# The last token block's chain rebuilt at the turn from layer to layer

**Profile.** How to read it: one execution, slowest core, us unless ns; L and a number is a source line. 1 busy time by engine, 2 the same in 40 slices (tenths; PEclk the granted TensorE clock), 3 DMA queues, 4 the chain that set the end, 5 groups by cost and what they waited for, 6 DMA issues and landing times.

```text
span 488.3 us, 17374 instructions; the slowest of 8 cores (482.9 to 488.3 us)
## 1 busy us (share of the span) xinstructions
PE 424.2 (87%) x6919; PEld 243.8 (50%) x6919; DVE 383.3 (78%) x1058; ACT 357.8 (73%) x989; POOL 221.9 (45%) x487
## 2 busy tenths in 40 slices
PE   6978998888998889998789998889998899979987
PEld 4623555523555523556424555434466344438876
DVE  5869985699984799885799875799974899985552
ACT  3679994599994599983699973699874799944341
POOL 4844566343565344565444465314475363551100
PEclk9989999999999999999999999999999999997999
DMA  4442500113000121000130000130021100000000
GB/s 92 140 132 65 194 9 12 27 26 82 3 15 9 26 61 45 3 18 9 28 84 18 3 19 11 27 97 3 3 85 34 26 15 3 3 1 2 1 11 12
DMA packets 26624, 17.78 MB, mean 36 GB/s; under 512 B 21784, under 2 KB 23204, under 8 KB 26160
## 3 DMA queue, kind: packets, MB, share of 16 engines
q1 hardware_dynamic: 26256, 16.61, 12.7%
q10 hardware_dynamic: 288, 0.07, 0.1%
HBM read 11.69 MB, written 0.26 MB: 24 GB/s over the span
## 4 chain that ended last, share of the span: by engine, by line
PE 25%; ACT 24%; DVE 21%; POOL 13%; issue 11%; DMA 3%; SPq 1%; ACTq 0%; POOLq 0%; DVEq 0%
ACT ex L907 21%; DVE negmax L661 13%; PE m L966 6%; POOL rstd L447 4%; PE mean L1098 2%; PE sc L1079 2%; PE sc L1137 2%; DMA row<-rows 2%; PE m L1137 2%; PE sc L1003 2%; DVE bn L601 1%; POOL rw L512 1%; PE m L1166 1%; PE sc L966 1%; POOL qf L483 1%
## 5 line engine op out<-in xcount | busy, mean ns | idle before, releaser
L907 ACT ACTIVATE ex<-sc,negmax 128x512 f32<-128x512 f32 x384 | 260.8, 727 | 19.3 <-DVE negmax L661 18.8
L661 DVE TENSOR_REDUCE negmax<-sc 128x1 f32<-128x512 f32 x384 | 244.6, 678 | 15.1 <-PE sc L1079 11.8
L1079 PE MATMUL sc<-kb,qb 96*32 96x512 bf16 x1536 | 137.0, 385 | 25.4 <-ACT ex L907 22.4
L1098 PE MATMUL mean<-ex,rw 128*32 128x512 f32 x768 | 101.2, 600 | 1.5 <-POOL rw L512 1.3
L1079 PEld LDWEIGHTS sc<-kb,qb 96*32 96x32 bf16 x1536 | 41.2, 95 | 106.6 <-ACT ex L907 88.0
L907 ACT ACTIVATION_READ_ACCUMULATOR ex<-sc,negmax 128x1 f32 x384 | 94.0, 245 | 0.0
L512 POOL TENSOR_TENSOR rw<-sel_sb,zinv 128x128 f32<-128x128 f32 x90 | 35.8, 398 | 122.7 <-DVE zinv L666 122.7
L447 POOL TENSOR_TENSOR rstd<-veps,nhalf 128x1 f32<-128x1 f32 x80 | 44.7, 560 | 82.0 <-DVE veps L610 81.6
L1021 PE MATMUL sc<-lay_sb 128*32 128x256 bf16 x460 | 27.1, 276 | 2.9 <-ACT ex L907 2.3
L859 ACT ACTIVATE kb<-m 96x512 bf16<-96x512 f32 x17 | 10.0, 590 | 26.0 <-PE m L1003 24.3
L1098 PEld LDWEIGHTS mean<-ex,rw 128*32 128x32 f32 x768 | 22.5, 110 | 11.9 <-POOL rw L512 4.2
(11 more groups left out here) (178 smaller groups left out, 709.1 us busy)
## 6 DMA issues: line engine op xcount, KB each, us to landing
qb<-qp SPq DMA_DIRECT2D x284, 16.0 KB
row<-rows SPq DMA_DIRECT2D x6, 448.0 KB, 6.1
fh_raw<-fh SPq DMA_DIRECT2D x2, 1024.0 KB, 6.1
w_sb<-w1t SPq DMA_DIRECT2D x6, 256.0 KB, 2.9
w_sb<-w2t SPq DMA_DIRECT2D x6, 256.0 KB, 3.7
g_sb<-gmat SPq DMA_DIRECT2D x1, 1024.0 KB, 7.2
wqk_sb<-wqk SPq DMA_DIRECT2D x1, 640.0 KB, 4.5
lay_sb<-lay SPq DMA_DIRECT2D x1, 576.0 KB, 5.8
```

Source lines behind the costliest of these rows:

```text
L661: nc.vector.tensor_reduce(negmax[:, s % RT:s % RT + 1], sc[s % NS][:, :], AX, ALU.max, negate=True).then_inc(max_ready, 1)
L907: nc.scalar.activation(ex[:, s % ET, :], sc[s % NS][:, :], ACT.Exp, bias=negmax[:, c:c + 1], accum_out=zsum[:, c:c + 1]).then_inc(exp_read ...
L1079: ins = nc.tensor.matmul(sc[s % NS][h * QS:h * QS + QS, :], qb[t % 2][:, h % 2, 2 * g + h // 2, q0:q0 + QS], kb[t % 2][:, 2 * g + h // 2, ...
L1098: ins = nc.tensor.matmul(mean[n * QS:(n + 1) * QS, :], rw[:, s % RT, :], ex[:, s % ET, :], start=(g == 0), stop=(g == NG - 1))
```

**Timings so far.**

| what | value |
|---|---|
| median time | 489.83 us (3 runs, 489.76 to 490.46) |
| span of the profiled execution, slowest core | 488.3 us (482.9 to 488.3 over the cores) |
| PE / PEld / DVE / ACT / POOL busy | 424.2 / 243.8 / 383.3 / 357.8 / 221.9 us |
| exponentials, ACT L907 | 384 of 727 ns |
| row maxima, DVE L661 | 384 of 678 ns |
| squareroot step of a norm, POOL L447 | 80 of 560 ns |

**Task.**

```
h = layernorm(x)                                     # 512 tokens x 128 features a core
for n in range(6):
    q, k = h @ wq.T + bq, h @ wk.T + bk              # 16 heads of 8 features
    w_avg = softmax(q k^T / sqrt(8)).mean(heads)     # 512 x 512
    sa = softmax(w_avg + rel) @ h
    h1 = LN(h + sa) * l1w + l1b
    h2 = LN(h1) * l2w + l2b
    ff = relu(h2 @ w1.T + b1) @ w2.T + b2            # 512 hidden
    h  = LN(h2 + ff) * l3w + l3b
x = x + h
x = x + gated_mlp(layernorm(x))                      # 128 -> 512 -> 512 -> 512 -> 128
```

**Change tried.**

- Every norm's epsilon is put into the statistics as a third group (count 0, mean 0, squares EPS * 128), so that the aggregation gives variance plus epsilon, and the DVE steps that added it and negated the mean are gone.
- For blocks 2 and 3 the residual h2 + b2 is made in turned form by ACT (h2r) and added by PE as the first product into the feed-forward's PSUM bank; the statistics and the third norm read that bank.
- The up product's bias comes ahead of the wait for the turned block; block 3's turned block is evicted by DVE in place of ACT.
- The keys of blocks 2 and 3 have their first bf16 part written by ACT straight from PSUM, the others made by DVE from PSUM.
- Block 3's keys are laid in three groups in three banks: 2 pairs of heads (evicted by ACT), 2 pairs (DVE) and 4 pairs (ACT), and the first scores wait for the groups that they need. The other blocks' two halves are laid one after the other (lay, lay_more).
- The last tile's weights are made apart from those of the three tiles ahead of it.
- All lags are new.

```diff
-    "sum_last": ("PE", 4.6, 4, 3.9, 3.4), "exp_mean": ("ACT", 6.3, 6.9, 6, 14.8), "turn_mean": ("PE", 7.7, 7.3, 7, 15.2),
-    "relative": ("DVE", 8.5, 10.1, 6.8, 7.8), "attend": ("PE", 11.5, 11, 11.3, 19), "residual": ("DVE", 13.4, 12.5, 12.7, 10.6),
-    "stats1": ("DVE", 14.2, 12.8, 13.1, 10.8), "aggr1": ("DVE", 14.3, 13.2, 13.1, 12.7),
...
-    "norm2": ("any", 22.6, 21.8, 22.5, 53.8), "token_bias": ("POOL", 23.5, 29.3, 36.6, 37.6),
-    "turn2": ("PE", 23.4, 23.3, 43.2, 43.7), "h2t": ("ACT", 24.2, 24.5, 46.3, 43.3), "up": ("PE", 24.9, 25.1, 48.1, 75.6),
...
-    "split_k": ("DVE", 50.1, 42.9, 109.6, 197.1), "split_q": ("POOL", 44, 103.4, 139.3, 167.2),
-    "lay": ("PE", 48.4, 72.8, 117.4, 250.9), "lay_low": ("ACT", 60.6, 69.6, 136.2, 246.5),
...
+    "sum_last": ("PE", 3.9, 3.8, 4.3, 3.7), "exp_mean": ("ACT", 6.1, 6.7, 6.3, 12.4), "turn_mean": ("PE", 6.9, 7.6, 6.9, 10.8),
+    "relative": ("DVE", 8.7, 8.6, 8.6, 13.8), "attend": ("PE", 11.7, 10.8, 9.9, 22.6), "residual": ("DVE", 13, 12.5, 11.6, 15),
+    "stats1": ("DVE", 14.2, 12.8, 12.6, 15.9), "aggr1": ("DVE", 16.1, 13.4, 13.5, 16.6), "weigh1": ("DVE", 13.5, 18.4),
...
+    "aggr2": ("DVE", 20.6, 20.9, 22.8, 41.6), "power2": ("POOL", 19.2, 20.1, 31, 29.6), "norm2": ("any", 20.2, 23.6, 24.1, 60.1),
+    "token_bias": ("POOL", 26.6, 25.9, 28.8, 31.6), "h2t_last": ("DVE", 64.2), "h2r": ("ACT", 51.1, 64.7), "lay_second": ("DVE", 236.4),
+    "lay_more": ("PE", 49.5, 68.1, 118.9, 107.7), "turn2": ("PE", 23.2, 23.6, 32.8, 59.7), "h2t": ("ACT", 24, 24.9, 50.1, 58.5),
+    "up": ("PE", 25.2, 25.5, 46, 66.2), "relu_low": ("ACT", 27.6, 27.4, 55.3, 78.4), "relu_high": ("ACT", 69.1),
+    "down": ("PE", 27, 30, 57.4, 83.6), "add": ("DVE", 29.2, 30.2, 23.3, 37.9), "stats3": ("DVE", 29.7, 30.9, 71.2, 121.6),
+    "aggr3": ("DVE", 32, 31.1, 73.9, 142.4), "weigh3": ("DVE", 78.7, 166.3), "power3": ("POOL", 30.8, 41.6, 53.3, 93.2),
+    "norm3": ("any", 32.8, 41.6, 79.1, 172.5), "turn3": ("PE", 36.1, 36.1, 78.3, 205.1), "h3t": ("ACT", 37.5, 48.2, 70.5, 168.8),
+    "project": ("PE", 37.4, 49.2, 94.1, 228.8), "kf": ("ACT", 43.5, 53.8, 94.4, 198), "qf": ("ACT", 38.4, 61.2, 105, 224.4),
...
+    "split_k": ("DVE", 43.4, 50.2, 97.6, 235.2), "split_q": ("POOL", 42.3, 98.5, 159.5, 186.6), "lay": ("PE", 47.2, 88.2, 134, 232.4),
+    "lay_low": ("ACT", 59.8, 79.1, 124.9, 247.5), "lay_high": ("ACT", 48.9, 74.6, 191.5, 263.1),
...
+        FOR_Q, FOR_K, LAY_LOW, LAY_HIGH, TURN2, DOWN, LAY_FIRST = range(7)
+        BANKS = (("m1", "m2", "m2", "m1", "m1", "m1"), ("sc0", "sc1", "sc2", "sc3", "sc2", "sc3", "m0"), ("mean", "m0", "m2", "m1"),
+                 ("sc0", "sc1", "sc2", "sc3", "m0", "m0"), ("m1", "m2", "sc0", "sc1", "m1", "m1"), ("m1", "m2", "m2", "m1", "sc2", "m1"))
 
         def banks_of(u, i):
             if u == 0:
                 return BANKS[1 if i % 2 else 2]
-            return BANKS[i == LAST]
+            if u == D:
+                return BANKS[3 if i == LAST else 0]
+            return BANKS[(0, 4, 5, 1)[i]]
...
-                gp.wait_ge(veps_ready[k], n + 1)
-                nc.gpsimd.tensor_tensor(rstd[:, k, i:i + 1], veps[:, k, i:i + 1], nhalf[:, :], ALU.pow).then_inc(rstd_ready[k], 1)
+                gp.wait_ge(mv_ready[k], n + 1)
+                nc.gpsimd.tensor_tensor(rstd[:, k, i:i + 1], mv[:, k, i, 1:2], nhalf[:, :], ALU.pow).then_inc(rstd_ready[k], 1)
...
+            nc.vector.memset(bn[:, :, :, 6:BN_EPS], 0.0).then_inc(eps_ready, 1)
+            nc.vector.memset(bn[:, :, :, BN_EPS:BN_EPS + 1], EPS * P).then_inc(eps_ready, 1)
...
-            def spread(k, i, n, eps, turned=True):
-
-                dve.wait_ge(mv_ready[k], n + 1)
-                nc.vector.tensor_scalar(veps[:, k, i:i + 1], mv[:, k, i, 1:2], eps, 0.0, ALU.add, ALU.add).then_inc(veps_ready[k], 1)
-                if turned:
-                    nc.vector.tensor_scalar(minus[:, k, i:i + 1], mv[:, k, i, 0:1], -1.0, 0.0, ALU.mult, ALU.add).then_inc(minus_ready[k], 1)
...
             def split_keys(u, i):
 
-                b = u * NT + i
-                done, before = k_parts(u, i, 0)
-                dve.wait_ge(kf_ready, b + 1)
-                wait_later(dve, lay_put, 2 * ((u - 1) * NT + i + 1))
-                full, parts = kf[:, i, :], kp[:, i, :, :]
-                nc.vector.tensor_copy(parts[:, 0, :], full).then_inc(done, 1)
-                dve.wait_ge(done, before + 1)
-                nc.vector.tensor_tensor(full, full, parts[:, 0, :], ALU.subtract).then_inc(done, 1)
-                dve.wait_ge(done, before + 2)
-                nc.vector.tensor_copy(parts[:, 1, :], full).then_inc(done, 1)
-                dve.wait_ge(done, before + 3)
-                nc.vector.tensor_tensor(parts[:, 2, :], full, parts[:, 1, :], ALU.subtract).then_inc(done, 1)
+                done = k_part[1]
+                made, bias = psum[banks_of(u, i)[FOR_K]][:, 0:P], col[:, u, C_BK:C_BK + 1]
+                rest, parts = kf[:, i, :], kp[:, i, :, :]
+                dve.wait_ge(*k_parts(u, i, 1))
+                nc.vector.scalar_tensor_tensor(parts[:, 1, :], made, bias, parts[:, 0, :], ALU.add, ALU.subtract).then_inc(done, 1)
+                nc.vector.scalar_tensor_tensor(rest, made, bias, parts[:, 0, :], ALU.add, ALU.subtract).then_inc(done, 1)
+                dve.wait_ge(*k_parts(u, i, 3))
+                nc.vector.tensor_tensor(parts[:, 2, :], rest, parts[:, 1, :], ALU.subtract).then_inc(done, 1)
+
+            def lay_second(u):
+                dve.wait_ge(*put_low(u, LAST))
+                wait_later(dve, scores_ready, (u - 1) * TILES)
+                nc.vector.tensor_copy(kb[u % 2][:, 2:PAIRS // 2, tokens(LAST)],
+                                      psum[banks_of(u, LAST)[LAY_LOW]][0:2 * ROWS, 0:2 * P].rearrange("r (a s) -> r a s", s=P)).then_inc(second_laid, 1)
...
-            def last_weights(t):
-                z = NZ - 1
-                dve.wait_ge(zinv_ready, t * NZ + z + 1)
-                c = (t * TILES + z * ZB) % RT
-                nc.vector.tensor_tensor(rw[:, c:c + ZB, :], sel_sb[:, :].unsqueeze(1).broadcast_to([P, ZB, QS]),
-                                        zinv[:, c:c + ZB].unsqueeze(2).broadcast_to([P, ZB, QS]), ALU.mult).then_inc(last_weights_ready, 1)
+            def last_weights(t, first, end):
+
+                c, n = (t * TILES + TILES - ZB) % RT, 2 * t + (end == ZB) + 1
+                dve.wait_ge(exp_ready, t * TILES + TILES - ZB + end)
+                nc.vector.reciprocal(zinv[:, c + first:c + end], zsum[:, c + first:c + end]).then_inc(last_zinv_ready, 1)
+                dve.wait_ge(last_zinv_ready, n)
+                nc.vector.tensor_tensor(rw[:, c + first:c + end, :], sel_sb[:, :].unsqueeze(1).broadcast_to([P, end - first, QS]),
+                                        zinv[:, c + first:c + end].unsqueeze(2).broadcast_to([P, end - first, QS]), ALU.mult).then_inc(last_weights_ready, 1)
...
-                nc.vector.tensor_scalar(zz[:, i:i + 1], res[:, i, E:E + 1], res[:, i, E:E + 1], EPS / 4, ALU.mult, ALU.mult).then_inc(zz_ready, 1)
+                nc.vector.tensor_scalar(bn[:, 0, i, BN_EPS:BN_EPS + 1], res[:, i, E:E + 1], res[:, i, E:E + 1], EPS * P / 4, ALU.mult, ALU.mult) \
+                    .then_inc(zz_ready, 1)
...
+                    for i in due("h2t_last", t, slot):
+                        if i < LAST:
+                            continue
+                        dve.wait_ge(turn2_ready, t * NT + i + 1)
+                        nc.vector.tensor_scalar(h2t[:, i, :], psum[banks_of(t + 1, i)[TURN2]][:, 0:P], col[:, t, C_W2:C_W2 + 1], col[:, t, C_B2:C_B2 + 1],
+                                                ALU.mult, ALU.add).then_inc(h2t_ready[1], 1)
...
-                        nc.vector.tensor_tensor(r3[:, i, :], psum[banks_of(t + 1, i)[0]][:, 0:P], h2[:, i, :], ALU.add).then_inc(added, 1)
+                        if i >= FAST:
+                            continue
+                        dve.wait_ge(down_ready, t * NT + i + 1)
+                        dve.wait_ge(h2_ready, t * FAST + i + 1)
+                        nc.vector.tensor_tensor(r3[:, i, :], psum[banks_of(t + 1, i)[DOWN]][:, 0:P], h2[:, i, :], ALU.add).then_inc(added, 1)
                     for i in due("stats3", t, slot):
-                        dve.wait_ge(added, t * NT + i + 1)
-                        stats(r3[:, i, :], 2, i)
+                        if i < FAST:
+                            dve.wait_ge(added, t * FAST + i + 1)
+                            stats(r3[:, i, :], 2, i)
+                        else:
+                            dve.wait_ge(down_ready, t * NT + i + 1)
+                            stats(psum[banks_of(t + 1, i)[DOWN]][:, 0:P], 2, i)
...
+                    dst, done = kp[:, i, 0, :], k_parts(u, i, 1)[0]
+                nc.scalar.activation(dst, psum[banks_of(u, i)[FOR_K]][:, 0:P], ACT.Identity, bias=col[:, u, C_BK:C_BK + 1]).then_inc(done, 1)
...
+            def lay_first(u):
+                act.wait_ge(first_put, u + 1)
```

(159 more changed lines are left out.)

132 lines of the change are left out of this document (75 added, 57 removed), and 16 rows, old and new, of tables (FINAL, STEPS).

**After the run.** Run time went down by 0.9%.

The changed kernel took 487.05 us (median of 4 runs, 485.4 to 487.28) against 490.14 us (489.76 to 491.97) for the kernel before: a ratio of 0.991 with a 95% interval of 0.9893 to 0.9927. By the medians it is 3.1 us faster, where 14 us were forecast.

What follows compares the result with a forecast made beforehand. Block 3's serial chain was taken to bound each layer turn: 3.0 us saved a turn, 15 for five, perhaps 1 more, 2 taken off. Predicted 475.8 us, range 469 to 483; chance of faster 0.92.

Steps and rivals of the forecast that it cites:

- the turns between layers: Five stretches from a layer's last exponential to the next's first, 22.4 us, bound only by block 3's serial chain; 15 us gain.
- the last layer's end: Last layer's start of the tail, which with DVE's smaller load among the tiles may give 1 us more.
- The sum of 3.0 us for a turn: All savings on block 3's chain at one layer turn added up: 3.0 us, or 15 us for five turns.
- The wait of block 3's second transposition: PE, held by 24 layout products, delays transposing h2a; half that layout moves ahead and the input comes earlier: about 1.0 us.
- Bias, eviction and residual: Block 3 in a turn: bias ahead of the wait and eviction on DVE, 0.3 us together; residual addition leaving the chain, 0.29.
- keys with the third epsilon: End of a turn: earlier key layout and first score, 0.6 us, plus one epsilon step leaving the chain, about 0.2.
- The first part: Stretch of a turn from the last exponential's sums' read-out to block 3's h2a; forecast to shorten by 0.6 us.
- the split of the last tile's weights: In each turn, making the last tile's weights apart was to save 0.2 us.
- The epsilon's removal counted as pure gain: Three epsilon steps leave each turn, 0.15 us and a hand-over, about 0.2 us each, 0.6 in all.
- The way to the other side: Moved steps hold up DVE and PE queues among the 64 tiles; 3.2 us lost a layer gives about 494; slower 0.05.
- The 2 us taken off for chains of blocks 1 and 2: Deduction of 2 us from the gain because the chains of blocks 1 and 2 now end close behind.

**Why the prediction was wrong, point by point.**

The main cause: the change lets GpSimd's norm step subtract the mean instead of adding its negative, and that step of 128x128 with two operations takes 0.80 us on that engine with subtract and multiply where it takes 0.45 to 0.49 with add and multiply. The rebuilt kernel with only the negated mean put back took 477.4 us, against 487.05 with the subtraction: 9.7 us for one operation. With the mean added instead of subtracted and no step of VectorE put back, which makes the normed values wrong, it took 473.9. The original kernel with only the subtraction put in took 506.3 us against 490.6. The prediction had 475.8 us, with 469 to 483 as its range; the kernel with the negated mean back is 1.6 us above that figure.

Of the 9.7 us about 1 may not be the subtraction's. In the profiled executions the first exponential came 1.1 us earlier with the negated mean back, and that start varies between executions, as said below.

- **That the turns between layers set the gain** was right: five turns gave 11.7 us as a mean of the cores, and the last layer's end another 2.3.
- **The sum of 3.0 us for a turn** was somewhat large; the mean of all turns is 2.35, and the turn taken apart here has 2.5. The wait of block 3's second transposition fell by 0.94 (1.0 said). Bias, eviction and residual gave 0.72 (0.6 said), and keys with the third epsilon 0.95 (0.8 said). The first part was mis-sized: two epsilon steps and the split of the last tile's weights were to give 0.6 and gave nothing. The epsilon steps gave about 0.5 behind block 3's attention product, but that product starts 0.64 us later, 4.30 instead of 3.66 us after the last exponential's sum was read. VectorE's new order starts the last weights 0.44 us later, which undid their split, and TensorE's new order puts block 2's second transposition and its bias products ahead of the product.
- **The epsilon's removal counted as pure gain** is the step that failed. It was priced by the DVE step of 0.15 us that goes. The other side of the same edit was not priced: the negated mean goes too, and with it GpSimd changes its operation. That line is part of the change, though the diff shown ahead of the prediction leaves it out, and GpSimd's step of 447 to 492 ns stood in the profile before. No row of that profile had this step with a subtraction; the subtractions that it had on GpSimd, of one 128x128 tensor from another, took 428 ns and would not have warned of the 797.
- **The way to the other side** was named as the queues among the 64 tiles, upset by the new places. The loss was there, but the new places were not its cause: with them all kept and only the sign put back, layers 1 to 4 took 193.6 us among their tiles, as before the change (193.8), against 200.4 with the subtraction. The 2 us taken off for chains of blocks 1 and 2 that end close behind are therefore not seen among the tiles either.

How 0.35 us become so many: GpSimd makes the norms of blocks 0 and 1 and the weights of the head sums one after the other, and TensorE's queue waits for each in its order. In a layer of the changed kernel in which the clock held, TensorE waited 0.6 us for block 0's rows from the third norm, 0.4 for its rows from the second and 0.2 for weights, 1.2 us in all against 0.7 before, and the stretch was 0.84 us longer than before. With the negated mean back it waited for none of them, and the stretch was as long as before. How the 0.84 us divide among the three waits was not taken apart. In 14 of the 32 stretches of layers 1 to 4 TensorE's granted clock fell from 1.0 to 0.5, the lower of its two levels, for about 3.4 us behind the waits, and the stretch grew by another 1.7 us. Filler products at that place removed all the falls and gave 3.1 us back (483.99 us). The slowest core, with falls in three of four layers, set the time, so the measured gain of 3.1 us is less than the 5.0 us by which the mean span fell.

Layer 0's tiles end later (74.4 us against 71.9) because the first exponential comes later, at 23.1 us as a mean of the cores against 20.8. The start's new order did not cost the time: with the old order put back the first exponential came at 21.9 us, but the kernel took 487.2 us. Kernels with the changed start had the first exponential at 20.9 to 23.1 us in their profiled executions, and in one core the first score waited 6.10 us for the queries' DMA; how much of the later start is the change's stays open.

The kernel before has a wait of 0.7 us for GpSimd at the same transposition and no falls in its 32 stretches. Why its idles do not bring them was not settled, nor was what picks the stretches of the changed kernel that are hit, as the same waits stand in a stretch whose clock held.

**What to carry to other kernels.**

- When an edit removes a small step, look at what its result fed: the instruction that used it changes form, perhaps on another engine. An instruction that no row of the profile has is not priced by its neighbour; it is worth a run by itself.
- That an engine is only 45% busy does not hide a slower step on it, if other queues stop at its results. Here six times some 0.35 us in a layer, 12.1 us of GpSimd's work in all, made 9.7 us of time in one kernel and some 16 in another.
- Compare stretches that should not have changed, not only the part that was rebuilt.

**What the runs showed of the hardware.**

- GpSimd's two-operation step on 128x128 f32 with scalars for each partition takes 447 ns with add and multiply and 797 ns with subtract and multiply, from the same operands. VectorE's step with subtract and multiply of that size took 328 to 342 ns in the second norm. A subtraction of one 128x128 tensor from another took 428 ns on GpSimd and 296 on VectorE, some 1.4 times as long. The Trainium skill, "GPSIMD Engine Reference", section "Performance versus the Vector engine", has GpSimd at 1.96 times the Vector engine's time for an addition of two tensors of 2048 elements a partition; the ratio here is smaller for that form and, at 2.3 to 2.4, larger for subtract and multiply.
- TensorE's clock fell after waits of 0.27, 0.27 and 0.57 us that followed one another within 2 us, and stayed at the lower level for about 3.4 us. Filler products ahead of these scores removed all 14 falls. Which of a core's layers were hit varied: one to three of four on a core.
